# Probs x v in two groups of four chunks per head, in a two-layer attention kernel

**Profiler page.** The page is one execution under the profiler, slowest core; times in us unless marked ns, Lnnn a source line. Parts: engine busy times, 40 slices in busy tenths (PEclk is TensorE's granted clock), DMA queues, the critical chain, the costliest instruction groups (busy, mean ns, idle before and its releaser), DMA issues.

```text
span 595.6 us, 12611 instructions
## 1 busy us (share of the span) xinstructions
PE 555.9 (93%) x4114; PEld 338.0 (57%) x4114; DVE 448.3 (75%) x774; ACT 346.7 (58%) x664; POOL 488.3 (82%) x238
## 2 busy tenths in 40 slices
PE   4979998999999998999996999999999999999995
PEld 3645544566665564566664565456665556555554
DVE  4387898778777898778775888677877778887534
ACT  3514567756665556756663655675666555666681
POOL 1603898998999988989998897779999998989891
PEclk9997999999999999999997999699999999999999
DMA  7530222222335322233331333312233532233002
GB/s 300 116 79 18 54 59 67 59 63 61 72 72 142 73 54 55 55 72 73 72 72 58 91 72 71 72 50 54 59 72 72 142 72 54 67 95 89 19 19 89
DMA packets 25236, 44.80 MB, mean 75 GB/s; under 512 B 5968, under 2 KB 16208, under 8 KB 25168
## 3 DMA queue, kind: packets, MB, share of 16 engines
q1 hardware_dynamic: 25168, 43.94, 29.4%
HBM read 4.33 MB, written 2.10 MB: 11 GB/s over the span
## 4 chain that ended last, share of the span: by engine, by line
PE 69%; DVE 17%; issue 6%; ACT 4%; POOL 2%; DMA 1%; DVEq 0%; POOLq 0%; SPq 0%; ACTq 0%
PE score_t L849 18%; PE acc L890 17%; PE score_q L866 16%; PE misc L918 10%; DVE max_part L643 8%; DVE rden L663 4%; PE acc L907 4%; POOL psums L492 2%; ACT probs L589 1%; DVE qk L723 1%; DVE xs L685 1%; DVE acc L671 1%; PE score_t L918 1%; DVE bn L691 1%; DMA xs<-in_x 1%
## 5 line engine op out<-in xcount | busy, mean ns | idle before, releaser
L643 DVE TENSOR_REDUCE max_part<-score_q 128x1 f32<-128x512 f32 x512 | 329.5, 678 | 107.0 <-PE score_q L866 104.5
L492 POOL TENSOR_TENSOR psums<-psums,probs 128x1024 f32<-128x1024 f32 x160 | 381.2, 2382 | 17.1 <-ACT probs L589 1.1
L589 ACT ACTIVATE probs<-score_t 128x512 f32<-128x512 f32 x496 | 280.5, 598 | 196.0 <-PE score_t L849 187.7
L866 PE MATMUL score_q<-k_stack,q_stack 96*128 96x512 f32 x512 | 210.1, 424 | 15.9 <-DVE max_part L643 14.9
L849 PE MATMUL score_t<-q_stack,k_stack 97*128 97x512 f32 x496 | 214.8, 436 | 7.9 <-issue 3.9
L849 PEld LDWEIGHTS score_t<-q_stack,k_stack 97*128 97x128 f32 x496 | 94.3, 191 | 84.0 <-issue 36.3
L890 PE MATMUL acc<-probs,v_now 128*32 128x256 f32 x2048 | 139.0, 389 | 0.0
L866 PEld LDWEIGHTS score_q<-k_stack,q_stack 96*128 96x128 f32 x512 | 98.8, 194 | 52.2 <-DVE max_part L643 34.2
L492 POOL TENSOR_TENSOR psums<-probs 128x1024 f32<-128x1024 f32 x32 | 76.3, 2385 | 58.6 <-ACT probs L589 57.0
L890 PEld LDWEIGHTS acc<-probs,v_now 128*32 128x32 f32 x2048 | 54.0, 110 | 66.1 <-issue 37.4
L663 DVE RECIPROCAL rden<-acc 128x128 f32<-128x128 f32 x62 | 58.5, 946 | 11.6 <-PE acc L907 11.6
(11 more groups left out here) (116 smaller groups left out, 388.8 us busy)
## 6 DMA issues: line engine op xcount, KB each, us to landing
q_stack<-qk_hi SPq DMA_DIRECT2D x64, 128.0 KB, 2.4
k_stack<-qk_hi SPq DMA_DIRECT2D x64, 128.0 KB, 2.4
attn<-head_out SPq DMA_DIRECT2D x124, 64.0 KB, 2.0
q_stack<-qk SPq DMA_DIRECT2D x32, 128.0 KB, 2.3
k_stack<-qk SPq DMA_DIRECT2D x32, 128.0 KB, 2.4
v_now<-v_next SPq DMA_DIRECT2D x6, 512.0 KB, 3.0
xs<-in_x SPq DMA_DIRECT2D x4, 512.0 KB, 6.0
probs<-in_w SPq DMA_DIRECT2D x4, 512.0 KB, 6.0
```

Of the source, the lines that this page charges most:

```text
L492: nc.gpsimd.tensor_tensor(total, probs[:, 0, :] if a == 1 else total, probs[:, a, :], ALU.add).then_inc(sum_done, 1)
L589: nc.scalar.activation(probs[:, c, HALF * u:HALF * u + HALF], score_bank(i, h, c, u)[:, :], ACT.Exp, scale=SCALE).then_inc(exp_done, 1)
L643: nc.vector.tensor_reduce(max_part[:, h % 2, k:k + 1], score_q[(UNITS * h + k) % MAXBANKS][:, :], AX_X, ALU.max, negate=True).then_inc(max ...
L866: nc.tensor.matmul(score_q[g % MAXBANKS][:, :], q_stack[0:PARTS, slot, P * c:P * c + P], k_stack[0:PARTS, slot, HALF * u:HALF * u + HALF], ...
```

**Starting point.**

| what | value |
|---|---|
| time, median of 3 runs | 598.62 us (597.75 to 601.18) |
| time of the profiled execution, its span | 597.7 us, 595.6 us |
| PE, PEld busy | 555.9 us (93%), 338.0 us |
| POOL busy | 488.3 us (82%) |
| DVE busy | 448.3 us (75%) |
| ACT busy | 346.7 us (58%) |
| granted TensorE clock, mean | 0.978 of full speed |
| chain that ended last | PE 69%, DVE 17%, issue 6%, ACT 4%, POOL 2% |
| ACT exponential (L589) waiting for PE scores (L849) | 187.7 us, 202 times |
| DVE maximum (L643) waiting for PE scores (L866) | 104.5 us, 102 times |
| PEld of probs x v (L890) idle before it, by issue | 37.4 us, 110 times |
| PEld of the scores (L849) idle before it, by issue and by ACT | 36.3 us and 34.6 us |

**Reference program.**

```python
x = x + attention_0(group_norm(x))      # B=2, C=256, T=32*32=1024, 8 heads of 32
x = x + attention_1(group_norm(x))
# attention, for each image and head:
q, k, v = split(W_qkv @ x + b_qkv)      # 1x1 convolutions
p       = softmax(q^T k / sqrt(32))     # 1024 x 1024
out     = p @ v                         # 1024 x 32
result  = W_proj @ out + b_proj
```

**Patch.**

- Probs x v comes in groups of four chunks after chunks 3 and 7 (before: two chunks after 1, 3, 5 and 7). One chunk of a head is left for the next head (before: two).
- The straight scores go first in chunks 0 and 4 only (before: in every even chunk); in the others the transposed ones go first.
- A projection's matmuls are dealt out over one, two or three chunks (before: two halves); each bank of v stands whole after one chunk.
- The reciprocals of a head come at the end of the head in which its denominators are made, the product and the high and low parts at the start of the head after that; those whose denominators are made in the first head of a pass, or in the very last head, keep the old places.
- Splits, residuals, statistics and norms move to new places, most of them after chunks 3 and 7; PE's transposes of the maxima wait for the results two heads back.

```diff
@@ -66,46 +66,49 @@
 
 
 EARLY_AT = {
-    0: ((3, 6), (4, 0), (4, 1, 0), (4, 1, 1)),
-    1: ((4, 2), (4, 2), (4, 3, 0), (4, 3, 1)),
-    2: ((4, 4), (4, 6), (4, 7, 0), (4, 7, 1)),
-    3: ((5, 0), (5, 0), (5, 1, 0), (5, 1, 1)),
-    4: ((5, 2), (5, 4), (5, 5, 0)),
-    5: ((5, 6), (5, 6), (5, 7, 0)),
-    6: ((6, 0), (6, 2), (6, 3, 0)),
-    7: ((6, 4), (6, 4), (6, 5, 0)),
-    8: ((6, 6), (7, 0), (7, 1, 0), (7, 1, 1)),
-    9: ((7, 2), (7, 4), (7, 5, 0), (7, 5, 1)),
+    0: (((4, 0), (4, 1), (4, 2)), (4, 3, 0), (4, 3, 1)),
+    1: (((4, 4), (4, 5), (4, 6)), (4, 7, 0), (4, 7, 1)),
+    2: (((5, 0), (5, 1), (5, 2)), (5, 3, 0), (5, 3, 1)),
+    3: (((5, 4), (5, 5), (5, 6)), (5, 7, 0), (5, 7, 1)),
+    4: (((6, 0),), (6, 1, 0)),
+    5: (((6, 2),), (6, 3, 0)),
+    6: (((6, 4),), (6, 5, 0)),
+    7: (((6, 6),), (6, 7, 0)),
+    8: (((7, 0), (7, 1), (7, 2)), (7, 3, 0), (7, 3, 1)),
+    9: (((7, 4), (7, 5), (7, 6)), (7, 7, 0), (7, 7, 1)),
 }
 LATE_AT = {
-    10: ((0, 0), (0, 0), (0, 1, 0), (0, 1, 1)),
-    11: ((0, 2), (0, 4), (0, 5, 0), (0, 5, 1)),
+    10: (((0, 0), (0, 1), (0, 2)), (0, 3, 0), (0, 3, 1)),
+    11: (((0, 4), (0, 5), (0, 6)), (0, 7, 0), (0, 7, 1)),
 }
 OUT_AT = {
-    0: ((1, 0), (1, 2), (1, 3, 0)),
-    1: ((1, 4), (1, 4), (1, 5, 0)),
-    2: ((1, 6), (1, 6), (1, 7, 0)),
-    3: ((2, 0), (2, 0), (2, 1, 0)),
+    0: (((1, 1), (1, 2)), (1, 3, 1)),
+    1: (((1, 4), (1, 5), (1, 6)), (1, 7, 1)),
+    2: (((2, 0), (2, 1), (2, 2)), (2, 3, 1)),
+    3: (((2, 4), (2, 5)), (2, 6, 0)),
 }
 
 
-
-STATS_AT = {0: (1, 3, 1), 1: (1, 5, 1), 2: (1, 7, 1), 3: (2, 1, 1)}
-AGGREGATE_AT, MEAN_AT, DEVIATION_AT, SECOND_AT = (2, 2, 0), (2, 3), (2, 4, 0), (2, 4, 0)
-VARIANCE_AT, VAR_AT = (2, 5), (2, 6, 0)
-ROOT_BEFORE = (2, 5)
+STATS_AT = {0: (1, 4, 0), 1: (2, 0, 0), 2: (2, 4, 0), 3: (2, 6, 1)}
+AGGREGATE_AT, MEAN_AT, DEVIATION_AT, SECOND_AT = (2, 7, 0), (3, 0), (3, 0, 1), (3, 0, 1)
+VARIANCE_AT, VAR_AT = (3, 1), (3, 1, 1)
+ROOT_BEFORE = (3, 1)
 
 
 NORMED = [(t, u) for u in range(HALVES) for t in range(CT)]
-NORMED_AT = [((3, 0, 0), (3, 1, 0)), ((3, 1, 1), (3, 2, 0)),
-             ((3, 3, 0), (3, 4, 0)), ((3, 5, 0), (3, 6, 0))]
-LOW_AFTER = [(3, 1), (3, 2), (3, 3), (3, 4)]
-
-
-AV_AT = {1: (-2, -1), 3: (0, 1), 5: (2, 3), 7: (4, 5)}
-LEFT = 2
-DEN_AT, TRANSPOSE_AT, EVAC_MAX_AT, INVERT_AT, NORMALIZE_AT = 3, 2, (2, 1), [(4, 0), (5, 0)], (5, 1)
-HIGH_OUT_AT, LOW_OUT_AT = (6, 0), (6, 1)
+NORMED_AT = [((3, 3, 0), (3, 3, 1)), ((3, 4, 1), (3, 5, 1)),
+             ((3, 6, 1), (3, 7, 0)), ((3, 7, 1), (4, 0, 1))]
+LOW_AFTER = [(3, 4), (3, 4), (4, 1), (4, 1)]
+
+
+AV_AT = {3: (-1, 0, 1, 2), 7: (3, 4, 5, 6)}
+LEFT = 1
+SCORE_FIRST = (0, 4)
+DEN_AT, TRANSPOSE_AT, EVAC_MAX_AT = 3, 2, (2, 1)
+
+
+FINISH_SOON = {"invert": [(0, (4, 0)), (0, (5, 0))], "product": [(0, (5, 1))], "high": [(0, (6, 0))], "low": [(0, (6, 1))]}
+FINISH_LATER = {"invert": [(0, (7, 1)), (0, (7, 1))], "product": [(1, (0, 1))], "high": [(1, (1, 0))], "low": [(1, (1, 1))]}
 WARM_UP = 9
 LAST_ORDER = [0, 2, 1, 3]
 
@@ -127,7 +130,26 @@
 
 def at_step(table, part, where):
 
-    return [k for k, steps in table.items() if steps[part] == where]
+    return [k for k, steps in table.items() if steps[part:part + 1] == (where,)]
+
+
+def finishing(what, first, last, h, where):
+
+
+    found = []
+    for back in (2, 1):
+        later, dens_in = back - 1, h - (back - 1)
+        if first and dens_in < 1:
+            continue
+        soon = dens_in == 0 or (last and dens_in == HEADS - 1)
+        found += [(back, n) for n, at in enumerate((FINISH_SOON if soon else FINISH_LATER)[what])
+                  if at == (later, where)]
+    return found
+
+
+def shares(table, where):
+
+    return [(k, n, len(steps[0])) for k, steps in table.items() for n, at in enumerate(steps[0]) if at == where]
 
 
 def attention_blocks(nc, x, w, bias, group_avg, ident, out):
...
@@ -405,13 +430,13 @@
                         take_values(i, 0)
                     if h == 0:
                         if not first:
+                            regroup(i - 1, HEADS - 2)
                             regroup(i - 1, HEADS - 1)
-                    elif h == 2:
-
-                        regroup(i, 0)
-                        regroup(i, 1)
-                    elif h > 2:
-                        regroup(i, h - 1)
+                    elif h >= 2:
+
+                        regroup(i, h - 2)
+                        if last and h == HEADS - 1:
+                            regroup(i, h - 1)
                     if last and h == 3:
                         for k in range(4):
 
...
@@ -767,19 +792,17 @@
                                     norm_second(i + 1)
                                 if here == VAR_AT:
                                     norm_var(i + 1)
-                            if h > 0 or not first:
-                                done = (i, h - 1) if h > 0 else (i - 1, HEADS - 1)
-                                if (c, u) in INVERT_AT:
-                                    invert_half(*done, INVERT_AT.index((c, u)))
-                                if (c, u) == NORMALIZE_AT:
-                                    product(*done)
-                                if (c, u) == LOW_OUT_AT:
-                                    head_out_low(*done)
-                            for k in [k for k in LATE_AT if LATE_AT[k][3] == here]:
+                            for k in at_step(LATE_AT, 2, here):
                                 split(i, k, None)
                             if not last:
-                                for k in [k for k, steps in EARLY_AT.items() if steps[3:] == (here,)]:
+                                for k in at_step(EARLY_AT, 2, here):
                                     split(i + 1, k, layer_next)
+                            for back, a in finishing("invert", first, last, h, (c, u)):
+                                invert_half(*head_before(i, h, back), a)
+                            for back, _ in finishing("product", first, last, h, (c, u)):
+                                product(*head_before(i, h, back))
+                            for back, _ in finishing("low", first, last, h, (c, u)):
+                                head_out_low(*head_before(i, h, back))
 
             nc.vector.memset(ones[:, :], 1.0).then_inc(const_set, 1)
 
@@ -873,6 +896,8 @@
                 pe.wait_ge(max_done, m + 1)
                 if prev:
                     pe.wait_ge(*prev)
+                if not (isinstance(m, int) and m < 3):
+                    pe.wait_ge(head_done, m - 2)
                 nc.tensor.transpose(max_bank(i, h), neg_max[:, h % 2, :], idn[:, :]).then_inc(max_tr, 1)
 
             def times_values(i, h, c):
...
@@ -883,6 +908,7 @@
                 if c == 0:
 
                     wait(pe, head_done, n - 1)
+                    pe.wait_ge(max_evac, HEADS * ITERS if isinstance(n, int) and n == HEADS * ITERS - 1 else n + 2)
                 if h == 0 and c % 4 == 0:
 
                     wait(pe, v_in[c // 4], 16 * i)
...
@@ -1017,14 +1067,14 @@
                     for c in range(CHUNKS):
                         for u in range(HALVES):
 
-                            if c % 2 == 0:
+                            if c in SCORE_FIRST:
                                 score(i, h, c, u)
                             for ahead, k in max_pieces(first, h, c, u):
                                 if h + ahead < HEADS:
                                     score_for_max(i, h + ahead, k)
                                 elif not last:
                                     score_for_max(i + 1, h + ahead - HEADS, k)
-                            if c % 2 == 1:
+                            if c not in SCORE_FIRST:
                                 score(i, h, c, u)
                         if c == TRANSPOSE_AT:
                             if h + 1 < HEADS:
@@ -1044,9 +1094,6 @@
                             elif not first:
                                 times_values(i - 1, HEADS - 1, CHUNKS + chunk)
                         if c == DEN_AT:
-                            if not (last and h == HEADS - 1):
-
-                                pe.wait_ge(max_evac, HEADS * i + h + 2)
                             if h > 0:
                                 denominators(i, h - 1, last)
                             elif not first:
@@ -1058,21 +1105,20 @@
                             if (h, c) == VARIANCE_AT:
                                 norm_variance(i + 1, prev)
                                 prev = (gn_step, GN_STEPS * (i + 2))
-                        for part in range(2):
-                            if not first:
-                                for k in at_step(OUT_AT, part, (h, c)):
-                                    project_out(i - 1, k, part, layer_prev, prev)
-                                    if part == 1:
-                                        prev = (res_done, 4 * (i - 1) + k + 1)
-                            for k in at_step(LATE_AT, part, (h, c)):
```

(107 more changed lines are left out.)

11 lines of the change are left out of this document (5 added, 6 removed).

**Outcome.** New time over old: 1.018, so slower.

| | before | after |
|---|---|---|
| time, median | 598.18 us (596.27 to 601.18, 4 runs) | 609.76 us (608.72 to 610.17, 4 runs) |
| span of the profiled execution | 595.6 us | 606.9 us |

After over before the ratio is 1.018, with a 95% interval of 1.0144 to 1.0216: the change makes the kernel slower.

A forecast was written before the change was run, and what follows sets the result against it. It took TensorE's group switches as the cost and GpSimd's untouched sums as the limit: of about 42 us saved, about 18 would reach the end, taking 598.18 us to 581 us, with 570 to 593 holding it 8 times in 10.

The forecast's parts named there:

- About 0.65 us is the switch in and out: Around each two-chunk group of probs x v on TensorE: of 1.09 us, about 0.45 streams and about 0.65 is switching.
- 42 us of TensorE in all: Over 32 heads, four groups become two: 64 switches less, saving about 42 us of TensorE time.
- 4 to 5 us a pass, 18 in all: Saving reaching the end: heads 0 to 3 give about 1 us each, the pass edges as much again.
- GpSimd has no wait in heads 4 to 7: In these heads of a pass GpSimd runs without a wait, 17.28 us a head, so faster TensorE only waits.
- at most about 10 us a pass: Ceiling on the gain from GpSimd, busy 126.1 of 136.0 us in pass 1; near 38 us in all.
- The holes of groups of four: Score gaps of about 1.5 us, over 2 with denominators, starve VectorE about 1 us a head; about 610 us, slower 0.08.
- the transposes that wait for results two heads back: TensorE's transposes now wait for results two heads back; counted against the gain, with no size given.

**Why the prediction was wrong.**

The main cause: groups of four save TensorE about 13 us and not 42, and they take it away from the scores for 2.0 us, with the denominators for 2.4 us and more, while VectorE, ScalarE and GpSimd run dry. Put alone into the kernel before, groups of four took it from 599.1 to 660.3 us. The other places of the change win back most of this, but not all. The two depend on each other: with these places and groups of two the kernel took 616.73 us, more than the 609.76 of the change. Of the 11.6 us lost, 4 to 6 are shown to be a stop at SP's queue; that the rest is what is left of the dry stretches is argued from the traces.

- *"About 0.65 us is the switch in and out", 42 us of TensorE in all.* This step failed first. It took the streaming of a chunk from the pace of the scores, 0.23 us for 512 columns with four tiles side by side. Measured, two chunks take 1.09 us and four take 1.97, so a chunk costs 0.44 us and the switch 0.21. The 64 switches saved are about 13 us, a third of the forecast. The trace of before would have told: two sets of eight matmuls of the same form, for the denominators, started 0.43 us apart. The Trainium skill, "TensorEngine Tiling (Array Packing)", Key Properties, says that a change of tiling mode drains TensorE; the trace agrees, with 0.37 and 0.41 us in which the weight loads are idle on the two sides of a group, but this idle time is not the net price.
- *"4 to 5 us a pass, 18 in all" reach the end.* This step failed too. Where TensorE's saving had the freest way, in the last pass, which prepares no other, 1.2 us were gained (102.8 for 104.0 from GpSimd's first sum of its first head to that of its last). One head there takes 14.55 us after the change and 14.62 before. These are the busy times of such a head, before and then after (stretch, length, PE, PEld, DVE, ACT, POOL, clock, DMA):

```profile
518.73:533.35 14.62, 13.89 (x113) 7.61 (x113) 11.91 (x22) 9.38 (x18) 11.90 (x5) 1.00 0.34 78
```

```profile
530.96:545.51 14.55, 14.13 (x115) 7.94 (x114) 12.12 (x22) 9.50 (x19) 11.92 (x6) 1.00 0.58 160
```

VectorE does 12 us of work in both and is idle 2.7 us before (14.62 less 11.91), in stops of 1.56, 0.63 and 0.51 us, and 2.4 us after, in one stop of 2.43 us behind the denominators of chunk 3. By this head, the saved switches end in that stop.

- *GpSimd has no wait in heads 4 to 7, which leaves at most about 10 us a pass.* This was read from one head, and it holds for heads 5 and 6: 17.25 to 17.73 us in passes 0 to 2. Head 4 took 18.5 us in each with waits for exponentials, and the pass from which the bound was taken lasted 139.7 us by GpSimd's first sums and not 136.0, of which it was busy 125.6. So the bound was about 14 us a pass. Its use was one-sided too: an engine without slack also loses whatever its feeder delays. Head 5 of pass 1 went from 17.25 to 18.70 us, and back to 17.23 when the first four projections of the next pass came earlier.
- *The holes of groups of four as the way in which it would end slower, about 610 us.* That way was named with its time, and the kernel took 609.76 us, but its chance was put at 0.08. That the number fits is partly luck, since 4 to 6 us of it come from SP's queue, which it did not count. It counted a hole of 1.5 us, where 1.97 was measured, and it charged the holes only to heads bound by VectorE. In the run with groups of four alone the wait of VectorE for scores rose from 104.5 to 167.2 us. The lower clock came as named: 0.960 for 0.978 over the span.
- *What the prediction did not see: SP's queue.* SP issues the DMAs in order. The new places put the split of the next pass's fourth projection at the end of head 5, and the row of maxima for head 6 stands in the queue behind the load that waits for it. TensorE waited 2.89 us there, with a mean granted clock of 0.64 in the 3 us after, and it stopped so once in each of passes 0 to 2. With only the first four projections earlier the kernel took 603.88 us, so this is 4 to 6 of the 11.6 us lost.
- *What the prediction held to be a burden, the transposes that wait for results two heads back.* By the table of waits of the changed kernel these came to about 3 us in all. The later finishing from which they come is a gain: with the first four projections earlier the kernel took 603.88 us, and with the reciprocals and products also back in chunks 4 to 6 of the next head 637.58. Two reciprocals beside a group fill VectorE's stop.

What stays open: about 5 us, or 0.8%, are left with the projections early, one of GpSimd's sums moved from head 4 to head 3 and the norm's matmuls a chunk sooner (602.8 us). By the traces they lie mostly in heads 3, 4 and 6 of the passes that also project, where VectorE and ScalarE still stop behind chunk 3. That these stops are their cause is argued from the trace; no run took them away. Nor did any run try alone the order of the scores, the projections dealt out over three chunks or the banks of v that stand whole after one chunk. And what sets the 0.44 us of a chunk, the column tiles or the plain float32 operands, no run separates.

**What to carry to other kernels.**

Price a switch by two group sizes, not by the idle time beside one group: the step from one to the other gives the cost of a piece, and only what is left is the switch. Take the pace of a piece from instructions of the same form and operand type. Before work on one engine is gathered into longer groups, compare the hole it leaves with what the consumers hold in their buffers, and have other work of those consumers ready to put into the hole. And when work is moved later, follow everything that stands behind it in an in-order queue, the queue that issues DMAs above all.

**What the runs showed of the hardware.**

- Short matmuls in four column tiles of 32 ran at 0.44 us for a chunk of eight of 256 columns, 55 ns each, half the pace that the scores' 0.23 us for 512 columns would give with four tiles side by side. The operands were plain float32, and each matmul of the program stood twice in the trace; those of the scores were float32r and stood once.
- The granted clock fell right behind a stop: behind a stretch of 3 us in which TensorE was busy 0.98 us, the next 3 us had a mean of 0.64. Over the span it was 0.978 before, 0.960 after, and 0.942 with groups of four alone (659.6 us).
- Equal work in groups of four, with nothing else moved, took 10% longer, with each engine's busy time but TensorE's the same within 1%: VectorE was busy 448.3 us in the span of 595.6 us and 447.4 us in that of 659.6 us, GpSimd 488.3 and 487.8.
